# Sixty quarter-array products in place of eleven full-array ones in TensorE's warm-up

## What was changed

The eleven full-array products (128 rows, 128 stationary columns, 128 moving columns, fp32) become fifteen rounds of four products. Each of the four takes one half of the rows and one half of the columns of the array, with 64 moving columns, and the two halves of the rows write to different banks.

```diff
-WARM = 11
+WARM = 15
...
                 pe.wait_ge(zeros_set, 1)
                 for _ in range(WARM):
-                    mm(bank[0][:, 0:P], idle[:], idle[:], start=True, stop=True)
+                    for row_half in range(2):
+                        for col_half in range(2):
+                            mm(half(bank[row_half], col_half)[:, 0:SEQ], half(idle, row_half)[:, 0:SEQ], half(idle, row_half)[:, 0:SEQ],
+                               start=True, stop=True)
```

## The program it belongs to

```python
# first block (q = x, k = v = ctx)
qn, kn, vn = ln(q), ln(k), ln(v)
qh, kh, vh = (einsum('btd,hed->bhte', n, W) for n, W in ((qn, Wq), (kn, Wk), (vn, Wv)))
p = softmax((einsum('bhte,bhse->bhts', qh, kh) + rel_bias[idx]) / 8)
x1 = q + einsum('bhts,bhse->bhte', p, vh).transpose(0, 2, 1, 3).reshape(B, T, 1024) @ fc_w.T + fc_b
x = x1 + gelu(ln(x1) @ W1.T + b1) @ W2.T + b2
# second block (input_features = ctx, query_feature = x)
norm_X, norm_F = ln(ctx), ln(x)
attended = attention(norm_F, norm_X, norm_X)
cross = gelu(attended @ fc1_w.T + fc1_b) @ fc2_w.T + fc2_b
nc = ln(cross)
out = norm_F + gamma2 * (cross + gamma1 * attention(nc, nc, nc))
```

## Where the time went without the edit

| | before |
|---|---|
| median of 3 runs | 139.84 us |
| the profiled execution | 140.18 us |
| its span, slowest core / all cores | 138.6 us / 137.4 to 138.6 us |
| PE busy | 129.8 us (94%), 1223 matrix products' records |
| DVE, ACT, POOL busy | 110.3, 87.3, 57.0 us |
| mean granted TensorE clock of the cores | 0.987 to 0.997 |
| granted clock of core 1 in every stretch of the first 30 us | 1.00 |
| chain that ended last | PE 83%, DVE 5%, issue 4%, DMA 2% |

### Profiler output for the unedited kernel

One profiled execution on the slowest core, in us unless ns is written; L12 is line 12 of the kernel. 1 busy time (PEld: TensorE's weight loads), 2 busy tenths in 40 slices (PEclk: granted clock), 3 DMA queues, 4 the chain that ended last, 5 costly groups with the idle time before them and its releaser, 6 DMA issues.

```text
span 138.6 us, 4131 instructions; the slowest of 8 cores (137.4 to 138.6 us)
## 1 busy us (share of the span) xinstructions
PE 129.8 (94%) x1223; PEld 103.4 (75%) x1223; DVE 110.3 (80%) x301; ACT 87.3 (63%) x188; POOL 57.0 (41%) x77
## 2 busy tenths in 40 slices
PE   5899999999999999999999999999999999899930
PEld 5778999744446999746777758789899998877720
DVE  0389988999998998899899967939894868958560
ACT  3066988919946583603642495977059999988700
POOL 2201443005452249009202469582415126559830
PEclk9999999999999999999999999999999999999997
DMA  1799920000000000000000000000000000000005
GB/s 33 215 315 307 275 89 1 5 0 0 0 5 2 0 0 2 5 0 0 7 0 5 2 0 0 5 0 0 5 0 2 5 2 0 0 5 2 5 0 151
DMA packets 3382, 5.02 MB, mean 36 GB/s; under 512 B 413, under 2 KB 2210, under 8 KB 3362
## 3 DMA queue, kind: packets, MB, share of 16 engines
q1 hardware_dynamic: 3090, 4.50, 10.8%
q10 hardware_dynamic: 272, 0.26, 0.5%
HBM read 4.24 MB, written 0.52 MB: 34 GB/s over the span
## 4 chain that ended last, share of the span: by engine, by line
PE 83%; DVE 5%; issue 4%; DMA 2%; ACT 1%; POOL 1%; DVEq 1%; ACTq 0%; POOLq 0%
PE bank L656 15%; PE bank L689 10%; PE bank L669 10%; PE bank L637 6%; PE bank L679 5%; PE bank L638 5%; PE bank L641 5%; PE bank L710 5%; PE bank L719 4%; DMA xcs<-in_xc 2%; PE bank L745 2%; PE bank L587 1%; PE bank L728 1%; PE bank L836 1%; PE bank L806 1%
## 5 line engine op out<-in xcount | busy, mean ns | idle before, releaser
L971 ACT ACTIVATE vbuf<-bank 128x512 f32<-128x512 f32 x22 | 12.2, 612 | 13.4 <-PE bank L656 13.4
L637 PE MATMUL bank<-kn_hi,m_lo 128*128 128x256 f32 x64 | 18.9, 296 | 0.2 <-DVE m_lo L1122 0.2
L638 PE MATMUL bank<-kn_hi,m_hi 128*128 128x256 f32 x64 | 18.1, 282 | 0.0
L641 PE MATMUL bank<-kn_lo,m_hi 128*128 128x256 f32 x64 | 18.1, 282 | 0.0
L963 ACT ACTIVATE kbuf<-bank 128x512 f32<-128x512 f32 x20 | 11.7, 599 | 7.8 <-PE bank L641 7.6
L669 PE MATMUL bank<-kbuf,qn 128*64 128x512 f32 x64 | 16.2, 594 | 0.0
L689 PEld LDWEIGHTS bank<-vbuf,probT 128*64 128x64 f32 x256 | 14.2, 137 | 2.4 <-issue 2.1
L421 POOL TENSOR_TENSOR prob<-prob,b_mx 128x1024 f32<-128x1024 f32 x5 | 10.5, 2100 | 11.4 <-DVE b_mx L1242 11.4
L689 PE MATMUL bank<-vbuf,probT 128*64 128x128 f32 x256 | 15.1, 273 | 0.0
L1441 POOL TENSOR_TENSOR z_rs<-z_mv,neg_half 128x2 f32<-128x2 f32 x8 | 5.5, 699 | 17.4 <-DVE z_mv L1173 17.4
L656 PE MATMUL bank<-vfc_lo,vn_hi 128*64 128x512 f16 x64 | 12.7, 383 | 0.0
(11 more groups left out here) (171 smaller groups left out, 319.2 us busy)
## 6 DMA issues: line engine op xcount, KB each, us to landing
hid<-in_heads_vf SPq DMA_DIRECT2D x1, 1024.0 KB, 10.2
xcs<-in_xc SPq DMA_DIRECT2D x3, 256.0 KB, 10.4
hid<-in_heads_kq SPq DMA_DIRECT2D x1, 512.0 KB, 7.4
rows<-in_rows SPq DMA_DIRECT2D x1, 512.0 KB, 12.0
ffn<-in_ffn SPq DMA_DIRECT2D x1, 512.0 KB, 13.1
out<-hid SPq DMA_DIRECT2D x3, 128.0 KB, 2.2
xcs<-in_xc SPq DMA_DIRECT2D x2, 128.0 KB, 4.5
hid<-in_heads_kq ACTq DMA_DIRECT2D x1, 256.0 KB, 4.2
```

What stands on the lines that cost most here:

```text
L637: mm(dst, m_lo[:, hp, par, :], kn_hi[:, g, :], start=True, stop=False)
L638: mm(dst, m_hi[:, hp, par, :], kn_hi[:, g, :], start=False, stop=False)
L641: last = mm(dst, m_hi[:, hp, par, :], kn_lo[:, g, :], start=False, stop=True)
L971: activation(vbuf[:, s % VRING, n * HP // 2:(n + 1) * HP // 2, :], by_head(from_), ACT.Copy).then_inc(v_evac_act, 1)
```

## Forecast, written ahead of the run

The prediction took TensorE to bound the kernel: a longer warm-up delays the first transpose by about 1.7 us, passed on nearly whole, so 139.84 + 1.7 = 141.5 us, range 140.2 to 143.6.

## Timing with the edit

The edit cost 2.9% of the run time.

The changed kernel takes 144.12 us, the median of 4 runs (143.49 to 144.14), against 139.72 us of the kernel before in 4 runs (139.28 to 140.05). The ratio is 1.029, with a 95% interval of 1.025 to 1.032: 4.4 us or 3% slower, 2.6 us more than forecast and above the range. The profiled execution took 143.49 us with a span of 141.9 us.

The account below looks back on a forecast made before the run.

Parts of the forecast that it names:

- TensorE bounds the kernel, and a delay at its start is handed on in full: Chain that ended last is 83% PE; nearly all of a 1.7 us delay of the first transpose reaches the total.
- Quarter products come no closer than 55 to 65 ns: In the warm-up, 120 records take 6.6 us at 55 ns, ending at 8.1, or 7.8 us at 65 ns, ending at 9.3.
- the 55 ns: Pace per record read from 16 records of 64*64 with 64 columns in 0.88 us at full clock.
- The prediction's other groups: 128-column records: 24 in 1.77 us (65 ns); alternating half-array products: 32 in 2.06 us (64 ns) and 1.75 us (55 ns).
- The transpose starts 1.1 to 2.3 us late: First real transpose after the warm-up, at 6.95 us before, is delayed by the longer warm-up, about 1.7 us.
- The way to the other side: Warm-up: 55 ns is serial streaming, four quarters overlap fully, time stays at 139.8 us; chance 0.13 for within 0.3%.
- the room: The 5.5 us for the warm-up before the first transpose at 6.95 us; only running past that can cost time.
- The clock as a side risk of 2 to 3 us: Lower array activity leaves the clock at 1.2 GHz for some time after the warm-up: 2 to 3 us more.
- The sign of the forecast: Whole kernel slower, at 141.5 us; chance 0.82 for slower.

Follow-up runs that it names:

- single quarter: Against the kernel before: 24 products on one quarter of the array (rows and columns 0 to 63) instead of eleven full-array products; 144.41 us, ratio 1.0305.
- two-quarter kernel: Against the changed kernel: 23 rounds of only the two diagonal quarters instead of 15 rounds of four; 141.33 us, ratio 1.009 to the kernel before.

## Looking back

### Why the prediction was wrong

The main cause, outright: the new warm-up is over too soon. Its sixty products overlap fourfold and take 3.48 us where the eleven took up to 5.04 us, and on most cores that is too short for TensorE's clock to have risen from 1.2 to 2.4 GHz by the time real work starts. In the profiled execution such a core computes at half speed up to 16 or 17 us, which costs it 3.4 us; in the other three executions the longest cores are about 4 us above the short ones. The slowest of the eight cores sets the time. What shows it: eight full-array products, 3.75 us long, gave 143.76 us (ratio 1.025) without any quarter product, and 22 rounds of quarter products instead of 15, 4.97 us at the low clock, gave 140.35 us (ratio 1.001) with nothing else changed. With the eight full products one execution had a single long core, 142.2 us, and took 143.75 us.

The early end also leaves TensorE idle for 0.75 to 1.19 us ahead of the first transpose. That this idle time is the cause is less likely, on the evidence of single cores: with the eight full products a core that was idle for only 0.41 us stayed at the low clock, while the slowest core of the kernel before, idle for 0.44 us, rose, and two cores of the changed kernel rose with 0.94 us.

Point by point:

- **TensorE bounds the kernel, and a delay at its start is handed on in full: right.** In one execution `prep_v` started at 15.20 us on a core that rose and at 18.59 us on one that didn't, 3.39 us apart, and the spans, 138.5 and 141.9 us, are 3.4 us apart.
- **Quarter products come no closer than 55 to 65 ns, so 120 records take 6.6 to 7.8 us: wrong, the step that failed first.** They came every (3.48 - 0.31) / 119 = 27 ns at 1.2 GHz. One quarter alone gives 107 ns, two on the diagonal 53 ns, four 27 ns: each quarter works at its own pace, and the issue set no floor at 55 ns. The Trainium skill (TensorEngine Tiling (Array Packing), Key Properties) says that tiles operate independently; the three numbers agree with it. At 2.4 GHz the records come closer still. With 22 rounds, on a core that rose early, the records that touch the stretch from 5.3 to 5.4 us are these:

```profile
5.11 0.47 PE L558 MATMUL bank<-idle 64*64 64x64 f32 x20
```

  The last one's own length is 0.22 us, so they came every (0.47 - 0.22) / 19 = 13 ns.
- **Where the 55 ns came from: a group that was not back to back.** The prediction divided 0.88 us by 16 records. The trace of the kernel before shows two bursts in that group (timelines of PE from 130.5 to 130.7 us, then from 130.9 to 131.25 us):

```profile
130.33 0.40 PE L796 MATMUL bank<-ident,small_exp 64*64 64x64 f32 x8
```

```profile
130.75 0.46 PE L796 MATMUL bank<-ident,small_exp 64*64 64x64 f32 x8
```

  Eight records in 0.40 us, of which the last one's own length is 0.22 us: (0.40 - 0.22) / 7 = 26 ns. Then nothing started until 130.75 us, and the second eight came every (0.46 - 0.22) / 7 = 34 ns. A pause shorter than a record's length does not show as idle time, since the record before still counts as busy. The prediction's other groups, at 55 to 65 ns, have 128 columns in place of 64. One quarter took 107 ns for 64 columns at 1.2 GHz, so 128 columns at 2.4 GHz should take the same, and half of it, 53 ns, where two parts of the array alternate (an estimate): that is streaming and no floor of the issue. The prediction also put these paces, read at full clock, on a warm-up that it knew to run at 1.2 GHz.
- **The transpose starts 1.1 to 2.3 us late: wrong.** It started at 5.70 to 5.95 us on all eight cores of the profiled execution, after the tile it needs, with PE idle for 0.75 to 1.19 us ahead of it. In the kernel before it started between 5.81 and 6.95 us.
- **The way to the other side, four quarters that overlap fully and fit in the room, with the time staying at 139.8 us: its first half is what happened, its end is not.** It treated the warm-up as filler that may end early at no cost. Its length is what it is there for: this is the step that decided the time.
- **The clock as a side risk of 2 to 3 us, left out of the sum: too small, on the wrong ground, and on top of a delay that was not there.** It cost 3.4 us between two cores of one execution, and 4.4 us between the medians. The ground named was lower activity of the array. By the paces measured, a round of four quarter records streams its 64 columns in 4 x 27 = 107 ns, and a full record its 128 columns in (5.04 - 0.42) / 21 = 220 ns, so four overlapping quarters load the array about as much. Fifteen rounds (3.48 us) and eight full products (3.75 us) lost 3% and 2.5%. A single quarter for 5.35 us raised the clock on none of the eight cores, so the worry holds for a warm-up that leaves most of the array idle.
- **The sign of the forecast (141.5 us, against 144.12 us measured) was right by luck:** 1.7 us from a delay that did not occur, against 4.4 us from a clock that the sum had left out.

The Trainium skill (TensorE: Matmul & The Clock Gate, Part 1) says that a warm-up is measured in time and not in a number of matmuls, and that the point of the rise varies from run to run. 120 records in 3.48 us did worse than 22 in 5.04 us, which agrees, and so do cores of one execution that part in the same warm-up. The single quarter, 5.35 us without a gap and no rise, limits the rule: in this kernel time with so little of the array at work did not do it.

### What to carry to other kernels

Measure a warm-up by how long it streams at the low clock and by whether the records after it are narrow on every core, not by its number of products; whatever makes its products faster has to be paid back in number. Read the spans of all cores before the sum: here two clusters in one execution told that something decided core by core, a clock that rose or not, set the time. And take a pace from a stretch that is shown to be back to back, by asking for it in pieces shorter than the group.

### What the runs showed that I had not expected

- Four quarters overlap fully even where each product is two fp32 records: 107, 53 and 27 ns a record for one, two and four quarters at 1.2 GHz, and 13 ns for four at 2.4 GHz.
- The granted clock read 1.00 on cores whose records ran at 1.2 GHz pace up to 16 us, and 0.50 only on a core that had risen first and fallen back. It did not show a core that had yet to rise.
- After a missed rise TensorE stayed at 1.2 GHz for some 10 us of real work in the changed kernel, up to between 16 and 17.4 us. With one quarter at work in the warm-up two cores rose between 12 and 14 us and six after 16.5 us.
- Two quarters kept busy raised the clock on all eight cores of the profiled execution, and one quarter on none. The runs tell that the two differ and not why. Of the 1.4 us that the two-quarter kernel still lost, some 0.8 us lie outside every core's span, and the rest is traced only as far as a later load on its two longest cores.
